# The reads of a skewed position band move from SyncE's queue to ScalarE's, in a fused attention and expert block

**Profiler page.** One profiled execution on the slowest core, in us unless ns is written; L12 is line 12 of the kernel. 1 busy time (PEld: TensorE's weight loads), 2 busy tenths in 40 slices (PEclk: granted clock), 3 DMA queues, 4 the chain that ended last, 5 costly groups with the idle time before them and its releaser, 6 DMA issues.

```text
span 383.3 us, 10450 instructions
## 1 busy us (share of the span) xinstructions
PE 359.5 (94%) x4042; PEld 269.5 (70%) x4042; DVE 249.1 (65%) x742; ACT 245.2 (64%) x511; POOL 139.2 (36%) x138
## 2 busy tenths in 40 slices
PE   8989798999999999999985898999999999999996
PEld 8687454554556755479544877879888888898795
DVE  1597611556787388899999686856786665364353
ACT  1434466644774576857885897788788777655421
POOL 0081000011675369654887865432711120131000
PEclk9989999999999999999999699999999999999999
DMA  8904445998988667799714000000000000000000
GB/s 273 387 24 118 147 165 188 231 229 238 292 204 176 136 147 161 191 181 198 139 15 205 0 3 0 2 2 0 3 28 2 2 1 0 29 3 0 30 0 29
DMA packets 58228, 40.06 MB, mean 105 GB/s; under 512 B 36692, under 2 KB 55516, under 8 KB 57923
## 3 DMA queue, kind: packets, MB, share of 16 engines
q1 hardware_dynamic: 51480, 34.79, 36.5%
q10 hardware_dynamic: 6699, 4.60, 3.8%
HBM read 21.65 MB, written 17.73 MB: 103 GB/s over the span
## 4 chain that ended last, share of the span: by engine, by line
PE 80%; DVE 11%; ACT 3%; issue 3%; DMA 2%; DVEq 0%; SPq 0%; POOL 0%; ACTq 0%; POOLq 0%
PE ps L1170 15%; PE ps L984 8%; PE ps L1010 8%; PE ps L1048 7%; PE ps L963 4%; PE ps L1153 4%; PE ps L968 4%; PE ps L1032 4%; PE ps L1155 4%; PE ps L1154 3%; PE ps L923 2%; PE ps L916 2%; PE ps L1012 2%; DMA RP<-in_ew 2%; PE ps L1067 2%
## 5 line engine op out<-in xcount | busy, mean ns | idle before, releaser
L1170 PEld LDWEIGHTS ps<-RE,RP 128*128 128x128 f32 x512 | 60.4, 192 | 3.7 <-issue 1.9
L1170 PE MATMUL ps<-RE,RP 128*128 128x128 f32 x512 | 62.1, 276 | 0.2 <-DVE x L889 0.2
L432 POOL TENSOR_TENSOR RS<-RS,mx 128x1232 f32<-128x1232 f32 x16 | 36.0, 2250 | 72.1 <-DVE mx L768 72.1
L668 ACT ACTIVATE RP<-ps,RL 128x512 f32<-128x512 f32 x64 | 43.8, 687 | 28.2 <-PE ps L1155 27.6
L889 DVE SCALAR_TENSOR_TENSOR x<-ps,RL,x 128x128 f32<-128x128 f32 x128 | 36.0, 344 | 31.1 <-PE ps L1170 30.3
L1010 PE MATMUL ps<-keysA,qT 128*128 128x512 f32 (+1 forms) x96 | 43.2, 532 | 1.9 <-DVE RS L762 1.8
L984 PEld LDWEIGHTS ps<-RP 64*32 64x32 f32 x2048 | 25.8, 105 | 26.2 <-issue 21.8
L436 POOL TENSOR_TENSOR RS<-RS,fac 128x1232 f32<-128x1232 f32 x16 | 36.0, 2250 | 20.0 <-DVE fac L778 19.3
L984 PE MATMUL ps<-RP 64*32 64x108 f32 x2048 | 37.4, 258 | 3.3 <-DVE RP L754 2.5
L1048 PEld LDWEIGHTS ps<-outV,RT 128*128 128x128 f32 (+1 forms) x320 | 37.3, 192 | 3.4 <-issue 2.8
L1048 PE MATMUL ps<-outV,RT 128*128 128x128 f32 (+1 forms) x320 | 38.7, 276 | 0.7 <-DVE y L786 0.6
(11 more groups left out here) (152 smaller groups left out, 694.3 us busy)
## 6 DMA issues: line engine op xcount, KB each, us to landing
skew_scratch<-RP SPq DMA_DIRECT2D x64, 216.0 KB, 3.8
RS<-skew_scratch SPq DMA_DIRECT2D x64, 154.0 KB, 4.3
vo_scratch<-RW ACTq DMA_DIRECT2D x1, 2464.0 KB
outV<-vo_scratch SPq DMA_DIRECT2D x4, 576.0 KB, 5.5
x<-in_x SPq DMA_DIRECT2D x4, 256.0 KB, 8.3
RE<-in_ew SPq DMA_DIRECT2D x1, 1024.0 KB, 4.8
RP<-in_ew SPq DMA_DIRECT2D x1, 1024.0 KB, 6.8
out<-x SPq DMA_DIRECT2D x4, 256.0 KB, 2.1
```

Of the source, the lines that this page charges most:

```text
L432: nc.gpsimd.tensor_tensor(s_heads(t), s_heads(t), wide(mx, t), ALU.subtract).then_inc(sm_sub, 1)
L668: nc.scalar.activation(ehT[:, k, :], ps[:, e1_bank(g, k), :], ACT.Silu, bias=eb1[:, k:k + 1]).then_inc(eh_done, 1)
L1170: last = nc.tensor.matmul(ps[:, e2_bank(g, e), D * k:D * k + D], ehT[:, 2 * e + i, P * k:P * k + P], ew2[:, 2 * e + i, :], start=(i == 0), ...
```

**Old kernel.**

| | before |
|---|---|
| median of three runs | 385.46 us (383.94 to 385.56) |
| profiled execution: own time, span | 385.06 us, 383.3 us |
| busy: PE, DVE, ACT, POOL | 359.5, 249.1, 245.2, 139.2 us |
| chain that ended last: PE, DVE, ACT, DMA, issue | 80%, 11%, 3%, 2%, 3% |
| write of one unit (216 KB), issue to landing | 3.8 us, median of 64 |
| shifted read (154 KB), issue to landing | 4.3 us, median of 64 |
| first and last issue of a shifted read | 66.1 and 179.3 us |

**Task.**

```python
hq = (q @ Wq).reshape(Bq, Lq, D_K, N_HEADS)
attn = einsum('bidn,bjdn->bijn', hq, hk)
idx = Lq - 1 - arange(Lq)[:, None] + arange(Lk)[None, :]
b_full = einsum('bidn,jdn->bijn', hq, head_r)
attn = attn + take_along_axis(b_full, idx[None, :, :, None], axis=2)   # each query row shifted by one
...
attn = softmax(attn / sqrt(128), axis=2)
out = (einsum('bijn,bjdn->bidn', attn, hv) * sigmoid(q @ head_w)) @ Wo + residual
...
x = x + xattn(layernorm(x)); x = x + ffn(layernorm(x)); x = x + ctx_gelu(layernorm(x)); x = x + experts(layernorm(x))
```

**Patch.** The function `rd_step` goes, unchanged apart from the engine, from SyncE's program to ScalarE's. The list ORDER is another one; three stretches of it are shown.

```diff
 ORDER = """
...
-bd10 bd11 bd12 ha4 bd13 hb4 bd14 rd0 bd15 bd16 ha5 bd17 rd1 hb5 bd18 bd19 rd2 ha6 ms0 bd20 bd21 bd22 rd3
+bd10 bd11 hb3 ha4 bd12 bd13 ms0 bd14 hb4 rd0 bd15 qw0 ha5 hb5 bd16 rd1 bd17 bd18 c0 bd19 mx0 hb6 ha6 rd2
...
-rd12 pv5 pu6 fg1 pt7 fh0 pv6 pu7 rd13 ft0 mx11 fg2 pv7 vi2 ya1 fh1 ft1 fg3 xb1 fh2 pt8 fd0 ft2 yx1 c12 fh3 yn1 rd14 mx12 rd15
+rd12 nm10 pu6 fg0 pt7 pv6 pu7 fh0 fg1 pt8 rd13 ft0 xb1 pv7 vi2 ya1 fg2 fd0 mx11 fh1 pu8 ft1 fg3 fh2 yx1 fd1 ft2 rd14 fh3 ex11 yn1 c12 fd2 ft3 fs1 pt9 fd3 pu9 fn1 gs0 c13 rd15
...
-c15 pu9 ex14 gn0 mx15 nm10 sp0
+c15 mx15 fq1 go0 rs0 nm11 ex14 pu10 pv9 nm12 sp0
...
 """
...
             def _(sp):
-                def rd_step(t):
-
-                    for k in range(NH // BQ):
-                        u = unit_of(t, k)
-                        sp.wait_ge(band_out[u % BR], 16 * (u // BR + 1))
-                    if t >= SLOTS:
-                        sp.wait_ge(pt_done, 3 * (t - SLOTS + 1))
-                    else:
-                        sp.wait_ge(pe_job, JOB_Q)
-                    for h in range(P // ROWS):
-                        src = skew[t][ROWS * h:ROWS * h + ROWS]
-                        rows = bass.AP(src.tensor, src.offset + ROWS - 1, [[NH * WIN - 1, ROWS], [WIN, NH], [1, J]])
-                        sp.dma_start(s_heads(t)[ROWS * h:ROWS * h + ROWS], rows).then_inc(pos_in[t % SLOTS], 16)
-
-                do = {"vi": vi_step, "bd": bd_step, "rd": rd_step}
+                do = {"vi": vi_step, "bd": bd_step}
...
             def _(act):
+                def rd_step(t):
+
+                    for k in range(NH // BQ):
+                        u = unit_of(t, k)
+                        act.wait_ge(band_out[u % BR], 16 * (u // BR + 1))
+                    if t >= SLOTS:
+                        act.wait_ge(pt_done, 3 * (t - SLOTS + 1))
+                    else:
+                        act.wait_ge(pe_job, JOB_Q)
+                    for h in range(P // ROWS):
+                        src = skew[t][ROWS * h:ROWS * h + ROWS]
+                        rows = bass.AP(src.tensor, src.offset + ROWS - 1, [[NH * WIN - 1, ROWS], [WIN, NH], [1, J]])
+                        act.dma_start(s_heads(t)[ROWS * h:ROWS * h + ROWS], rows).then_inc(pos_in[t % SLOTS], 16)
```

More of the change, by code:

```diff
@@ L68 @@
 ORDER = """
-ha0 hb0 ha1 bd0 bd1 bd2 hb1 bd3 ha2 bd4 bd5 bd6 hb2 bd7 ha3 bd8 bd9 hb3 bd10 bd11 bd12 ha4 bd13 hb4 bd14 rd0 bd15 bd16 ha5 bd17 rd1 hb5 bd18 bd19 rd2 ha6 ms0 bd20 bd21 bd22 rd3 qw0 hb6 bd23 ha7 bd24 bd25 hb7 c0 bd26 bd27 bd28 hb8 bd29 mx0 bd30 ha8 ex0 c1 rd4 bd31 c2 bd32 nm0 vi0 vi1 bd33 bd34 mx1 ha9 hb9 bd35 rd5 ha10 ex1 c3 bd36 bd37 pt0 mx2 hb10 mx3 nm1 bd38 bd39 ex2 ha11 c4 bd40 pu0 rd6 bd41 pt1 nm2 mx4 hb11 ex3 bd42 bd43 nm3 pu1 ex4 rd7 pv0 bd44 nm4 pt2 ha12 pv1 rd8 c5 hb12 mx5 bd45 pu2 bd46 pt3 ex5 bd47 pu3 pv2 xb0 c6 pv3 ya0 bd48 pt4 bd49 rd9 yx0 mx6 bd50 nm5 ha13 bd51 rd10 c7 mx7 ex6 hb13 c8 bd52 pu4 yn0 bd53 ha14 pt5 nm6 fs0 ex7 bd54 mx8 rd11 hb14 bd55 fn0 c9 bd56 mx9 ha15 bd57 fi0 bd58 hb15 bd59 nm7 ex8 pu5 bd60 ex9 bd61 fx0 c10 bd62 mx10 nm8 bd63 pv4 fq0 ex10 c11 nm9 fg0 pt6 rd12 pv5 pu6 fg1 pt7 fh0 pv6 pu7 rd13 ft0 mx11 fg2 pv7 vi2 ya1 fh1 ft1 fg3 xb1 fh2 pt8 fd0 ft2 yx1 c12 fh3 yn1 rd14 mx12 rd15 ex11 fd1 c13 fs1 pu8 fd2 ft3 pt9 ex12 fn1 mx13 fd3 gs0 ex13 c14 mx14 gx0 c15 pu9 ex14 gn0 mx15 nm10 sp0 pv8 ex15 fi1 gh0 nm11 fx1 pv9 nm12 pt10 go0 rs0 pu10 fq1 pt11 nm13 pu11 fg4 pv10 rx0 fg5 pt12 fh4 rn0 fh5 pv11 vi3 ft4 ya2 nm14 pu12 fg6 rh0 m0.0 fd4 yx2 pt13 xb2 m0.1 rl0 ft5 fh6 pv12 m0.2 pu13 yn2 rw0 fs2 m0.3 pt14 rb0 m0.4 nm15 ft6 fd5 fg7 n0.0 fn2 m0.5 pv13 fi2 fh7 sp1 ft7 pu14 m0.6 fd6 fx2 pt15 fd7 gs1 m0.7 pv14 fq2 xb3 gx1 n0.1 fg8 m0.8 gn1 pu15 m0.9 fg9 gh1 m0.10 pv15 fh8 fh9 ya3 n0.2 m0.11 yx3 go1 rs1 ft8 n0.3 yn3 fg10 m0.12 ft9 fd8 fh10 n0.4 m0.13 rx1 fd9 fs3 ft10 m0.14 n0.5 fg11 rn1 m0.15 fn3 n0.6 fi3 fh11 fd10 rh1 n0.7 fx3 ft11 m1.0 rl1 m1.1 fd11 m1.2 fq3 m1.3 m1.4 rw1 m1.5 gs2 fg12 m1.6 m1.7 gx2 rb1 n1.0 m1.8 fg13 gn2 fh12 n1.1 m1.9 gh2 n1.2 m1.10 go2 ft12 rs2 fh13 m1.11 fg14 n1.3 ft13 m1.12 m1.13 rx2 fd12 n1.4 m1.14 m1.15 rn2 fd13 fg15 n1.5 rh2 fh14 m2.0 m2.1 fh15 rl2 n1.6 ft14 m2.2 m2.3 fd14 ft15 m2.4 m2.5 rw2 fd15 m2.6 gs3 m2.7 n1.7 m2.8 gx3 rb2 n2.0 m2.9 gn3 m2.10 m2.11 gh3 n2.1 m2.12 go3 m2.13 rs3 n2.2 m2.14 rx3 n2.3 n2.4 m2.15 rn3 n2.5 rh3 m3.0 m3.1 rl3 m3.2 n2.6 m3.3 m3.4 n2.7 m3.5 m3.6 m3.7 m3.8 rw3 m3.9 m3.10 rb3 n3.0 m3.11 n3.1 n3.2 m3.12 m3.13 n3.3 n3.4 m3.14 m3.15 n3.5 n3.6 n3.7
@@ new lines @@
+ha0 hb0 ha1 bd0 bd1 bd2 hb1 bd3 bd4 bd5 ha2 hb2 bd6 bd7 bd8 bd9 ha3 bd10 bd11 hb3 ha4 bd12 bd13 ms0 bd14 hb4 rd0 bd15 qw0 ha5 hb5 bd16 rd1 bd17 bd18 c0 bd19 mx0 hb6 ha6 rd2 bd20 bd21 ex0 c1 bd22 bd23 hb7 rd3 mx1 vi0 vi1 ex1 nm0 bd24 bd25 c2 ha7 bd26 mx2 bd27 pt0 bd28 bd29 ha8 ex2 hb8 nm1 c3 bd30 pu0 bd31 mx3 pt1 hb9 bd32 pu1 bd33 ex3 ha9 rd4 nm2 bd34 pv0 nm3 pt2 pv1 pu2 bd35 ha10 pv2 pt3 rd5 bd36 bd37 hb10 c4 bd38 bd39 ha11 mx4 xb0 hb11 rd6 bd40 bd41 c5 mx5 ex4 bd42 bd43 pu3 rd7 nm4 hb12 bd44 ha12 c6 ex5 bd45 bd46 mx6 pt4 ex6 nm5 pv3 rd8 bd47 c7 bd48 pu4 bd49 pt5 ya0 mx7 yx0 yn0 hb13 rd9 ha13 nm6 c8 bd50 bd51 ha14 mx8 hb14 fs0 ex7 rd10 bd52 bd53 c9 bd54 mx9 bd55 fn0 hb15 rd11 ex8 bd56 nm7 bd57 ha15 ex9 c10 bd58 mx10 bd59 fi0 pv4 fx0 bd60 ex10 bd61 c11 nm8 bd62 pu5 nm9 bd63 pt6 fq0 pv5 rd12 nm10 pu6 fg0 pt7 pv6 pu7 fh0 fg1 pt8 rd13 ft0 xb1 pv7 vi2 ya1 fg2 fd0 mx11 fh1 pu8 ft1 fg3 fh2 yx1 fd1 ft2 rd14 fh3 ex11 yn1 c12 fd2 ft3 fs1 pt9 fd3 pu9 fn1 gs0 c13 rd15 mx12 gx0 fi1 pv8 pt10 gn0 mx13 ex12 fx1 c14 gh0 ex13 mx14 c15 mx15 fq1 go0 rs0 nm11 ex14 pu10 pv9 nm12 sp0 ex15 fg4 pv10 rx0 pt11 pu11 nm13 fg5 rn0 nm14 pt12 pv11 vi3 xb2 fh4 fh5 ft4 fg6 pu12 ft5 ya2 m0.0 fd4 fg7 rh0 m0.1 pt13 fd5 yx2 yn2 fh6 m0.2 rl0 pu13 pv12 ft6 m0.3 pt14 fh7 rw0 fs2 fd6 m0.4 fn2 pu14 nm15 pv13 ft7 fi2 m0.5 rb0 n0.0 fx2 fd7 m0.6 pt15 fq2 gs1 sp1 pv14 gx1 n0.1 fg8 m0.7 gn1 pu15 fg9 fh8 gh1 m0.8 pv15 fh9 ya3 n0.2 ft8 xb3 m0.9 go1 rs1 yx3 n0.3 m0.10 fg10 ft9 m0.11 fh10 n0.4 m0.12 rx1 fd8 yn3 ft10 fs3 m0.13 n0.5 fg11 rn1 fd9 m0.14 n0.6 fn3 m0.15 rh1 fi3 fd10 fh11 fx3 n0.7 m1.0 ft11 rl1 m1.1 m1.2 fd11 fq3 m1.3 m1.4 rw1 m1.5 gs2 m1.6 fg12 rb1 n1.0 n1.1 gx2 m1.7 gn2 m1.8 fg13 gh2 m1.9 n1.2 fh12 fh13 go2 rs2 m1.10 n1.3 ft12 m1.11 fg14 m1.12 rx2 ft13 n1.4 fd12 m1.13 m1.14 rn2 fg15 fd13 m1.15 fh14 rh2 n1.5 m2.0 rl2 fh15 m2.1 m2.2 ft14 n1.6 m2.3 m2.4 fd14 ft15 m2.5 m2.6 rw2 fd15 gs3 m2.7 m2.8 rb2 m2.9 n1.7 gx3 n2.0 m2.10 gn3 m2.11 gh3 n2.1 m2.12 go3 rs3 rx3 n2.2 m2.13 n2.3 n2.4 n2.5 rn3 m2.14 m2.15 n2.6 m3.0 m3.1 rh3 m3.2 m3.3 rl3 m3.4 m3.5 n2.7 m3.6 m3.7 m3.8 m3.9 rw3 m3.10 m3.11 rb3 m3.12 n3.0 n3.1 m3.13 m3.14 n3.2 n3.3 m3.15 n3.4 n3.5 n3.6 n3.7
@@ L668, in m_step @@
                     nc.scalar.activation(ehT[:, k, :], ps[:, e1_bank(g, k), :], ACT.Silu, bias=eb1[:, k:k + 1]).then_inc(eh_done, 1)
-                do = {"fn": fn_step, "yx": yx_step, "gx": gx_step, "rx": rx_step, "fx": fx_step,
+                do = {"rd": rd_step, "fn": fn_step, "yx": yx_step, "gx": gx_step, "rx": rx_step, "fx": fx_step,
                       "pre": pre, "ha": ha_step, "hb": hb_step, "bd": bd_step, "c": c_step, "ex": ex_step, "pt": pt_step, "pu": pu_step, "fq": fq_step, "fg": fg_step,
```

**Estimate beforehand.** TensorE was taken to bound the kernel while the bands are made. 8 to 10 us of added TensorE idle time less 3 to 4 us given back made about 5 us more: 390.0 us, range 382 to 400.

**Outcome.** New time over old: 1.0082, so slower.

| | before | after |
|---|---|---|
| median of 20 runs each | 385.12 us (382.48 to 387.0) | 388.01 us (386.13 to 393.85) |
| ratio, 95% interval | | 1.0082 [1.0062, 1.0103] |
| profiled execution: own time, span | 385.06 us, 383.3 us | 389.15 us, 387.1 us |
| write of one unit, issue to landing | 3.8 us | 3.1 us |
| shifted read, issue to landing | 4.3 us | 4.0 us |

The changed kernel is slower by 0.8%, about 3 us.

The account below looks back on a forecast made before the run.

Parts of the forecast that it names:

- TensorE bounds, so freeing SyncE wins little: From 40 to 200 us TensorE is busy 152.2 of 160 us, so even free reads on SyncE win back little.
- The move adds about 31 us of issue to ScalarE: 64 shifted reads, each holding the issuing queue 0.488 us, land on an engine busy 104.7 of 160 us.
- A quarter to a third of it, 8 to 10 us, shows on TensorE as idle time: During band making, ScalarE's 2 us issue blocks outlast TensorE's two-unit lead, so 8 to 10 of 31 us become idle time.
- The first read waits about 2 us for a write to land: It stands three copies behind its last needed unit, whose write takes 3.8 us, so ScalarE waits some 2 us more.
- Mostly the first four and the last four tiles: Most of the 8 to 10 us idle falls at first tiles, lacking attention products, and last, where ScalarE is nearly full.
- 3 to 4 us come back, as SyncE's queue is free and the new place of `sp0` fills the wait for the expert weights: Unblocked SyncE writes and part of ScalarE's 4.59 us wait filled return 3 to 4 of 6.6 us idle, 200 to 240 us.
- The strongest way to the other side: New list hides nearly all reads in ScalarE's idle time; filled wait and freed queue remain, near 381.5 us; faster outcome 0.23.

**Why the kernel became slower, and where the prediction held.**

The main cause is the move and not the list: the issue time of the reads, about 33 us (64 issues of 0.510 us), now sits on ScalarE, which copies the bands that TensorE waits for. With the new list and the reads left on SyncE the kernel took 1.0022 [0.9993, 1.0051] of the time before; with them on ScalarE 1.0082 [1.0062, 1.0103]. The difference, 0.6% or 2.3 us (0.9 to 3.7 us with both intervals), is the price of the move under this list. Under the old list the same move cost 15 us (399.35 us), and four more tiny transfers per tile on ScalarE, which wait for nothing and move next to nothing, cost another 29 us (416.89 us): it is issuing on ScalarE that costs.

By which path the 2.3 us arise under the new list is not shown. In the profiled executions TensorE's idle time grew by 10.0 us when the reads moved under the old list, and by 20.5 us with the tiny transfers. When they moved under the new list it did not grow: 28.3 us with the reads on SyncE, 27.9 us on ScalarE. At the two places compared, near 70 us and near 202 us, TensorE now waits for ScalarE behind the issues where it otherwise waits for VectorE. What is longer is its busy time, at a lower granted clock. From a point ahead of the first read on, the profiled execution with the reads on ScalarE takes 2.5 us longer, in line with the 2.3, and its clock is lower in two stretches: 0.86 for 1.00 from 66 to 78 us, and 0.91 for 0.96 from 200 to 240 us. Over all runs the granted clock is 0.985 as the mean of 19 runs with the reads on ScalarE and 0.9935 of 10 with them on SyncE; if all work ran at the clock's pace, that would be worth 3.3 us (an estimate: 1.5% of 386 us less 0.65% of 383 us), more than the whole price. Some of it has nothing to do with the reads: in the two profiled executions the clock differs before the first of them, 0.96 for 1.00 in the first 40 us. How much of the rest the reads cause stays open.

The steps of the prediction, one by one:

- *TensorE bounds, so freeing SyncE wins little.* Nothing speaks against it: the new list without the move gained nothing (384.43 against 384.45 us), and with the move the kernel became slower. What the freed queue alone gives was not measured; it is inside the 2.3 us.
- *The move adds about 31 us of issue to ScalarE.* Held: 64 x 0.510 us.
- *A quarter to a third of it, 8 to 10 us, shows on TensorE as idle time.* This term was mis-sized: the price is 2.3 us, and TensorE's idle time did not grow. The forecast counted a block of four issues as 2 us in which ScalarE does nothing. Where activations had been handed to the engine first, they ran beside the issues: 2.1 us of issue left 0.70 us of standing still. With the old list, about half of the 33 us showed.
- *The first read waits about 2 us for a write to land.* Missed: its issue began at 66.76 us, 0.5 us behind the end of the activation before it (65.55 + 0.69).
- *Mostly the first four and the last four tiles.* Open. With the first four tiles' reads alone on ScalarE the kernel took 1.0064 of the time before, with the other twelve's alone 1.0049, with intervals of 0.3% either way. At the end, the last tile's issues made TensorE wait 1.29 us, but its next wait shrank from 1.68 to 0.20 us; the other gaps from 180 to 200 us (0.67, 0.86 and 0.78 us) are there with all reads on SyncE too.
- *3 to 4 us come back, as SyncE's queue is free and the new place of `sp0` fills the wait for the expert weights.* Missed for the wait: ScalarE's was 3.95 us for 4.59 before, and TensorE's gap behind it 4.16 us for 3.46. The load starts when the last content scores are done, at 210 us after and 200 before; `sp0` and the load moved together.

So the direction came from the right engine and the right 31 us. That the total came near (5 us forecast, 3 measured) is partly luck: the price was put 6 to 8 us too high and the give-back 3 to 4 us, and the two errors have opposite signs. The strongest way to the other side, a list that hides nearly all the reads, came true for the reads: some 30 of 33 us cost no time. The kernel did not end near 381.5 us because the other half, the filled wait, was not there.

On the queue itself the Trainium skill bears, in "DMA: Bandwidth & Descriptors", section "Issuing engines are not separate DMA queues": transfers from several issuing engines run on the same 16 DMA engines, and starting them on several engines saves only the time it takes to initiate them, usually small beside the transfer. The traces agree: under the new list a read landed in 4.0 us (median) from either queue, and the issue, 0.510 us of it, is small beside that. Yet here it decides, since the engine that now pays it also computes: 15 us under the old list.

That issues and activations overlap fits the Trainium skill, "Perfetto Trace Analysis", section "Per-instruction lifecycle: what the profiler-reported window actually captures": an activation is pushed to a queue and the sequencer goes on to the next instruction. The trace of the changed kernel agrees: two activations and a copy run from 69.27 to 70.78 us while four issues of reads, from 69.26 to 71.39 us, are under way on the same engine.

**What to carry to other kernels.**

A transfer issued on a computing engine holds that engine's queue for its issue time, here about half a microsecond each whether it moves 154 KB or 128 bytes; count that time against the engine's idle time before moving it, and place the issues behind work already handed to the engine. A change that brings a new order along is two changes: time the order alone before reading the price of the other from its trace, since most of the new gaps here belonged to the order. Two traces also differ by what the granted clock did in each execution, here by 2.2 us before the first read. A give-back that rests on a later place in the list needs a look at what starts the transfer waited for, because that may move too.

**What was not expected.**

The same 33 us of issue cost 2.3 us under one list and 15 us under another, and the next 28 us cost 29. Whether the last is because ScalarE's slack was used up, or because the added issues stand right behind others with no work handed over in between, no run tells apart. ScalarE's other waits shrank to make room under the new list: that for VectorE's sums is 20.7 us in all with the reads on SyncE and 13.6 with them on ScalarE. And after gaps of about the same size near 70 us (1.7 and 1.5 us) the granted clock fell in one execution (0.86 from 66 to 78 us) and stayed at 1.00 in another.
